# Attention and gated feed-forward on eight cores: down weights summed from the ring, first rows ahead of K's weights, a wait between GpSimd's sums

## The diff under test

Four edits. (1) All four plain units of down have their sums made by VectorE from the ring; GpSimd's load into `acc` and its five sums are gone, and `acc` gets its rows of x at j = 3 in sequence 0 too. (2) The load of K's weights waits for the first four tiles of rows; the copies of the three attention weights to scratch come behind the stores of groups 3, 4 and 5 of the gate and up sums; ScalarE issues the loads of rows 4 to 10 in other steps. (3) The tiles of rows whose reciprocal deviations are worked out together are grouped otherwise, and the first K and Q projections stand between them. (4) Each of GpSimd's five sums waits for the one before it.

```diff
-FROM_RING = (0, 1, 2)
-DN_PREP = {21: ((3, 0),), 22: ((3, 1),), 23: ((3, 2),), 24: ((3, 3),), 25: ((3, 4),)}
-GROUPS = ((0, 2), (2, 5), (5, 9), (9, 13), (13, 16))
+GROUPS = ((0, 2), (2, 4), (4, 8), (8, 11), (11, 16))
+FIRST_ROWS = {0: (), 1: (4, 5), 2: (6,), 3: (7, 8, 9, 10)}
# order(0)
-        o += [("B", 0), ("B", 1), ("G", 0), ("L", 0), ("L", 1), ("T", 0), ("B", 2), ("B", 3), ("B", 4), ("G", 1)]
-        o += [("L", 2), ("T", 1), ("L", 3), ("T", 2), ("L", 4), ("T", 3)]
-    o += [("K", 0, eb) for eb in range(4)] + [("Q", 0, eb) for eb in range(4)]
-        o += [("B", 5), ("B", 6), ("B", 7), ("B", 8), ("G", 2), ("L", 5), ("T", 4)]
-    ahead = {0: [("B", 9), ("B", 10)], 1: [("B", 11), ("B", 12)], 2: [("G", 3)], 4: [("B", 13), ("B", 14)], 5: [("B", 15)], 6: [("G", 4)]}
+        o += [("B", 0), ("B", 1), ("G", 0), ("L", 0), ("L", 1), ("T", 0), ("B", 2), ("B", 3), ("G", 1)]
+        o += [("L", 2), ("T", 1), ("L", 3), ("T", 2), ("T", 3)]
+        o += [("K", 0, 0), ("B", 4), ("K", 0, 1), ("B", 5), ("K", 0, 2), ("B", 6), ("K", 0, 3), ("B", 7), ("G", 2)]
+        o += [("Q", 0, 0), ("Q", 0, 1), ("Q", 0, 2), ("L", 4), ("Q", 0, 3), ("T", 4), ("L", 5), ("B", 8), ("B", 9), ("B", 10), ("G", 3)]
+    ahead = {1: [("B", 11), ("B", 12)], 2: [("B", 13)], 3: [("B", 14)], 4: [("B", 15), ("G", 4)]}
# SyncE, sequence 0
-                    for p in (0, 2, 1):
-                        q.wait_ge(*at(f"WQ{p}", 0))
-                        q.dma_start(out=scr_qkv[p], in_=h[...])
                     for idx in range(GU_FIRST):
                         gu_store(idx)
+                        if idx in (3, 4, 5):
+                            p = (0, 2, 1)[idx - 3]
+                            q.wait_ge(*at(f"WQ{p}", 0))
+                            q.dma_start(out=scr_qkv[p], in_=h[...])
...
-                        for o, k in DN_PREP.get(past[1], ()) if past is not None else ():
-                            if k == 0:
-                                dn_store_raw(o)
-                            dn_store(o, k)
# GpSimd
-            qkv_first(0)
...
+            g.wait_ge(*at("LX3", 0, 3))
+            qkv_first(0)
...
-                g.tensor_tensor(to[0], a11, a12, ALU.add)
-                g.tensor_tensor(to[2], a11, a22, ALU.add)
+                g.tensor_tensor(to[0], a11, a12, ALU.add).then_inc(*ev("gx", idx, 0))
+                g.wait_ge(*at("gx", idx, 0))
+                g.tensor_tensor(to[2], a11, a22, ALU.add).then_inc(*ev("gx", idx, 2))
+                g.wait_ge(*at("gx", idx, 2))
...
-            def cast_dn(o):
-                for C in range(4):
-                    g.wait_ge(*at(f"OS{C}", 0, 0))
...
-                        if s == 0:
-                            for o, k in DN_PREP.get(u, ()):
-                                if k == 0:
-                                    g.wait_ge(*at("RD0", o))
-                                add_dn(g, o, k)
...
-                        if s == 0 and u == 20:
-                            cast_dn(3)
# VectorE, down_plain(n)
-                        if n in FROM_RING and r == 0:
+                        if r == 0:
# ScalarE
-                            if s == 0 and hf == 1 and j == 9:
-                                dn_stored(a)
-                                for C in (C21, C22, C12, C11):
-                                    load_acc(s, hf, C)
-                            if j == 3 and s > 0:
+                            if j == 3 and (s > 0 or hf == 1):
```

More of the change, by code:

```diff
@@ L56 @@
 GU_FIRST = 18
-FROM_RING = (0, 1, 2)
-DN_PREP = {21: ((3, 0),), 22: ((3, 1),), 23: ((3, 2),), 24: ((3, 3),), 25: ((3, 4),)}
-DN_LAST = (("DS0", 3, 4), ("DS1", 3, 1), ("DS2", 3, 2), ("DS3", 3, 3))
 MAGIC = float(0x5F3759DF)
-GROUPS = ((0, 2), (2, 5), (5, 9), (9, 13), (13, 16))
+GROUPS = ((0, 2), (2, 4), (4, 8), (8, 11), (11, 16))
+FIRST_ROWS = {0: (), 1: (4, 5), 2: (6,), 3: (7, 8, 9, 10)}
 FIRST_DMA_T = 14
@@ L117, in order @@
     if s == 0:
-        o += [("B", 0), ("B", 1), ("G", 0), ("L", 0), ("L", 1), ("T", 0), ("B", 2), ("B", 3), ("B", 4), ("G", 1)]
-        o += [("L", 2), ("T", 1), ("L", 3), ("T", 2), ("L", 4), ("T", 3)]
-    o += [("K", 0, eb) for eb in range(4)] + [("Q", 0, eb) for eb in range(4)]
-    if s == 0:
-        o += [("B", 5), ("B", 6), ("B", 7), ("B", 8), ("G", 2), ("L", 5), ("T", 4)]
-    ahead = {0: [("B", 9), ("B", 10)], 1: [("B", 11), ("B", 12)], 2: [("G", 3)], 4: [("B", 13), ("B", 14)], 5: [("B", 15)], 6: [("G", 4)]}
+        o += [("B", 0), ("B", 1), ("G", 0), ("L", 0), ("L", 1), ("T", 0), ("B", 2), ("B", 3), ("G", 1)]
+        o += [("L", 2), ("T", 1), ("L", 3), ("T", 2), ("T", 3)]
+        o += [("K", 0, 0), ("B", 4), ("K", 0, 1), ("B", 5), ("K", 0, 2), ("B", 6), ("K", 0, 3), ("B", 7), ("G", 2)]
+        o += [("Q", 0, 0), ("Q", 0, 1), ("Q", 0, 2), ("L", 4), ("Q", 0, 3), ("T", 4), ("L", 5), ("B", 8), ("B", 9), ("B", 10), ("G", 3)]
+    else:
+        o += [("K", 0, eb) for eb in range(4)] + [("Q", 0, eb) for eb in range(4)]
+    ahead = {1: [("B", 11), ("B", 12)], 2: [("B", 13)], 3: [("B", 14)], 4: [("B", 15), ("G", 4)]}
     def score(x):
@@ L233, in build_program @@
                  "max", "nm", "ex", "rec", "bn", "pv", "gs", "nw", "gn", "ln0", "ln", "nrm", "stat", "xsum", "cp", "chain", "hm", "sil", "hp", "tsum",
-                 "add", "accb", "gp", "dp", "dr", "BL"]
-        for base, n in (("LX", 8), ("LR", 2), ("XT", 2), ("WQ", 3), ("WS", 3), ("WL", 3), ("RW", 3), ("GS", 3), ("RD", 1), ("DS", 4), ("DR", 2),
+                 "add", "accb", "gp", "gx", "dr", "BL"]
+        for base, n in (("LX", 8), ("LR", 2), ("XT", 2), ("WQ", 3), ("WS", 3), ("WL", 3), ("RW", 3), ("GS", 3), ("DS", 4), ("DR", 2),
                         ("WA", 2), ("WB", 2), ("NA", 2), ("NB", 2), ("XL", 4), ("OS", 4), ("PT", 2), ("AT", 2)):
@@ L323, in quarters_dn @@
         def quarters_dn(o):
-            if o in FROM_RING:
-                return [plain_w(o, k // 2)[:, (k % 2) * 1792:(k % 2 + 1) * 1792] for k in range(4)]
-            return [accb[:, k * 1792:(k + 1) * 1792] for k in range(4)]
+            return [plain_w(o, k // 2)[:, (k % 2) * 1792:(k % 2 + 1) * 1792] for k in range(4)]
         def sum_dn(o, k):
[L330 to L333, removed]
+            n = (5 * o + k) % 4
+            return tmpb[:, n * 2048: n * 2048 + 1792]
         def sem_dn(o, k):
-            return f"DS{(5 * FROM_RING.index(o) + k) % 4 if o in FROM_RING else k % 4}"
+            return f"DS{(5 * o + k) % 4}"
         def add_dn(e, o, k):
@@ L341, in add_dn @@
             a, b, op = ((a11, a12, ALU.add), (a21, a22, ALU.add), (a11, a22, ALU.add), (a21, a11, ALU.subtract), (a12, a22, ALU.subtract))[k]
-            e.tensor_tensor(sum_dn(o, k), a, b, op).then_inc(*ev("dr" if o in FROM_RING else "dp", o, k))
+            e.tensor_tensor(sum_dn(o, k), a, b, op).then_inc(*ev("dr", o, k))
         def row_ready(e, s, ti):
@@ L350, in ring_sums_stored @@
         def ring_sums_stored(e):
-            for g in range(5 * len(FROM_RING) - 4, 5 * len(FROM_RING)):
-                e.wait_ge(*at(f"DS{g % 4}", FROM_RING[g // 5], g % 5))
+            for n in range(16, 20):
+                e.wait_ge(*at(f"DS{n % 4}", n // 5, n % 5))
         def ring_stored(e, o):
@@ L364, in dn_stored @@
                 e.wait_ge(*at(f"DR{n}", 3))
-            for n in range(4):
-                e.wait_ge(*at(*DN_LAST[n]))
+            ring_sums_stored(e)
         def dma_t(s, i):
@@ L401, in unit_done @@
                     q.wait_ge(*at("dn", 0, 0, u - NQ, part, 1))
-                    if u - NQ in FROM_RING:
-                        ring_stored(q, u - NQ)
+                    ring_stored(q, u - NQ)
                 else:
@@ L425, in dn_store_raw @@
                 for n, k in ((0, 0), (1, 2)):
[L426 to L429, removed]
+                    q.wait_ge(*at(f"N{'AB'[n]}{slot_of(0, NQ + o)}", o))
                     q.dma_start(out=scr_dn[5 + n][:, o * 1792:(o + 1) * 1792], in_=quarters_dn(o)[k]).then_inc(*ev(f"DR{n}", o, by=16))
             def dn_store(o, k):
-                q.wait_ge(*at("dr" if o in FROM_RING else "dp", o, k))
+                q.wait_ge(*at("dr", o, k))
                 q.dma_start(out=scr_dn[k][:, o * 1792:(o + 1) * 1792], in_=sum_dn(o, k)).then_inc(*ev(sem_dn(o, k), o, k, by=16))
@@ L448, in sync_prog @@
                 if s == 0:
-                    for p in (0, 2, 1):
-                        q.wait_ge(*at(f"WQ{p}", 0))
-                        q.dma_start(out=scr_qkv[p], in_=h[:, 6144 + p * 4096: 6144 + (p + 1) * 4096]).then_inc(*ev(f"WS{p}", by=16))
                     for idx in range(GU_FIRST):
                         gu_store(idx)
+                        if idx in (3, 4, 5):
+                            p = (0, 2, 1)[idx - 3]
+                            q.wait_ge(*at(f"WQ{p}", 0))
+                            q.dma_start(out=scr_qkv[p], in_=h[:, 6144 + p * 4096: 6144 + (p + 1) * 4096]).then_inc(*ev(f"WS{p}", by=16))
                         if idx == GU_FIRST - 4:
@@ L476, in sync_prog @@
```

(34 more changed lines are left out.)

## The computation

```python
def reference(x, w_qkv, w_out, b_out, w_gate, w_up, w_down):   # x: 32 x 2048 x 1024 f32
    xn = layernorm(x)
    q, k, v = split(xn @ w_qkv.T)                              # inner size 512
    attn = softmax(causal(q @ k.T * 512 ** -0.5))
    a = (attn @ v) @ w_out.T + b_out
    g = xn @ (w_gate / 127).T                                  # w_gate, w_up, w_down: int32
    u = xn @ (w_up / 127).T                                    # hidden size 3072
    f = (silu(g) * u) @ (w_down / 127).T
    return x + a + f
```

## Baseline

| | before |
|---|---|
| median of 3 runs | 2589.91 us (2589.02 to 2590.94) |
| the profiled execution, its own time | 2570.95 us |
| span of its slowest core, core 5 | 2569.4 us (cores 2546.8 to 2569.4) |
| TensorE busy | 2464.4 us, 96% |
| VectorE, ScalarE, GpSimd busy | 58%, 30%, 25% |
| TensorE busy in 480 to 560 us, core 5 / 6 / 7 | 59.95 / 58.82 / 66.45 us |
| TensorE busy in 80 to 130 us, core 5 / 7 | 38.62 / 44.03 us |
| one of VectorE's 15 sums of down weights in 375 to 480 us | 1086 ns |

### Its profile

How to read it: one execution, slowest core, us unless ns; L and a number is a source line. 1 busy time by engine, 2 the same in 40 slices (tenths; PEclk the granted TensorE clock), 3 DMA queues, 4 the chain that set the end, 5 groups by cost and what they waited for, 6 DMA issues and landing times.

```text
span 2569.4 us, 36525 instructions; the slowest of 8 cores (2546.8 to 2569.4 us)
## 1 busy us (share of the span) xinstructions
PE 2464.4 (96%) x11689; PEld 1129.0 (44%) x11689; DVE 1482.8 (58%) x1794; ACT 778.1 (30%) x1164; POOL 645.5 (25%) x1164
## 2 busy tenths in 40 slices
PE   4798999979999999999999999999999999999999
PEld 2354444434444444444444444444444444444444
DVE  4635654346734366766754357767773436676675
ACT  3442242313224324124414323214522432401320
POOL 1882635232311012223311011223330101101110
PEclk9899999989999999999999999999999999999999
DMA  9887789776553554577573355568665356455544
GB/s 230 196 201 161 229 246 252 194 195 236 176 165 75 138 201 161 187 242 253 176 232 89 90 155 204 167 213 291 180 207 157 71 131 213 155 166 212 208 153 164
DMA packets 219257, 473.43 MB, mean 184 GB/s; under 512 B 138816, under 2 KB 147520, under 8 KB 196928
## 3 DMA queue, kind: packets, MB, share of 16 engines
q1 hardware_dynamic: 188096, 369.64, 46.5%
q10 hardware_dynamic: 15120, 76.55, 8.9%
q0 software_dynamic: 15856, 24.91, 7.2%
HBM read 392.43 MB, written 71.57 MB: 181 GB/s over the span
## 4 chain that ended last, share of the span: by engine, by line
PE 88%; DVE 4%; DMA 3%; issue 2%; ACT 2%; POOL 1%; ACTq 0%; DVEq 0%; POOLq 0%; SPq 0%
PE psP L774 24%; PE psS L774 18%; PE psP L873 11%; PE psS L873 10%; PE psP L726 8%; PE psS L694 4%; PE psP L733 4%; PE psP L705 3%; PE psP L902 2%; PE psS L902 1%; DMA acc<-w_out 1%; PE psS L705 1%; DVE tmp L1056 1%; DMA wr<-scr_dn 1%; DVE mx L1012 1%
## 5 line engine op out<-in xcount | busy, mean ns | idle before, releaser
L1056 DVE SCALAR_TENSOR_TENSOR tmp<-psP,tmp 128x1024 f32<-128x1024 f32 x288 | 352.7, 1225 | 358.7 <-PE psP L774 333.1
L774 PE MATMUL psS<-xs,wr 128*128 128x512 bf16 x2304 | 528.6, 379 | 5.4 <-ACT h L1239 5.4
L774 PE MATMUL psP<-xn,wr 128*128 128x512 bf16 x1536 | 367.9, 383 | 21.3 <-DMA wr<-scr_gu 13.9
L647 POOL TENSOR_TENSOR h<-tmp,sil 128x512 bf16<-128x512 f32 x96 | 111.0, 1156 | 1095.7 <-ACT sil L1274 1095.7
L1056 DVE SCALAR_TENSOR_TENSOR tmp<-psS,tmp 128x1024 f32<-128x1024 f32 x288 | 351.0, 1219 | 47.7 <-PE psS L774 45.0
L774 PE MATMUL psP<-xs,wr 128*128 128x512 bf16 x1536 | 364.0, 380 | 2.0 <-DVE xs L945 1.5
L774 PEld LDWEIGHTS psS<-xs,wr 128*128 128x128 bf16 x2304 | 225.2, 98 | 277.9 <-issue 6.8
L774 PEld LDWEIGHTS psP<-xn,wr 128*128 128x128 bf16 x1536 | 150.8, 98 | 205.9 <-issue 28.3
L774 PEld LDWEIGHTS psP<-xs,wr 128*128 128x128 bf16 x1536 | 150.7, 98 | 185.4 <-issue 6.1
L726 PE MATMUL psP<-xn,h 128*128 128x512 bf16 x1024 | 228.5, 382 | 2.3 <-ACT xn L1222 2.3
L1012 DVE TENSOR_REDUCE mx<-psS 128x1 f32<-128x128 f32 (+7 forms) x64 | 82.6, 1290 | 250.1 <-PE psS L696 250.1
(11 more groups left out here) (135 smaller groups left out, 2633.2 us busy)
## 6 DMA issues: line engine op xcount, KB each, us to landing
wr<-scr_gu SPq DMA_DIRECT2D x96, 1024.0 KB, 6.2
wr<-scr_dn SPq DMA_DIRECT2D x98, 896.0 KB, 4.9
wr<-scr_gu SPq DMA_DIRECT2D x96, 768.0 KB, 5.6
acc<-x_t ACTq DMA_DIRECT2D x32, 1024.0 KB, 11.8
out<-acc SPq DMA_DIRECT2D x30, 1024.0 KB, 8.3
xst<-x_in ACTq DMA_DIRECT2D x50, 512.0 KB, 5.6
h<-scr_qkv ACTq DMA_DIRECT2D x9, 1024.0 KB, 12.7
xs<-w_gu POOLq DMA_DIRECT2D x30, 256.0 KB, 7.7
```

Of the source, the lines that this page charges most:

```text
L647: g.tensor_tensor(hpart(0, j), t3[:, 512:1024], sil[:, 0:512], ALU.mult).then_inc(*ev("hp", s, hf, j, C11))
L774: m = t.matmul(ps[:, mat * 512:(mat + 1) * 512], wr[:, w0: w0 + 128], mov, start=(start and dc == 0), stop=(dc == 3), skip_group_check=not ...
L1056: v.scalar_tensor_tensor(dst, ps, sign * DEQ, other, ALU.mult, op).then_inc(*ev("chain", s, hf, j, key))
```

## Timing with the edit

Change in run time: -1.3%.

| | before | after |
|---|---|---|
| median | 2589.47 us (2581.51 to 2590.94, 4 runs) | 2553.76 us (2550.72 to 2561.1, 4 runs) |
| ratio after / before | | 0.987, 95% interval 0.9844 to 0.9895 |
| the profiled execution, its own time | 2570.95 us | 2561.1 us |
| span of its slowest core | 2569.4 us (core 5) | 2559.6 us (core 4) |
| mean of its eight spans | 2559.1 us | 2547.4 us |

The kernel is 35.7 us faster by the medians, but the two profiled executions lie only 9.9 us apart.

The account below looks back on a forecast made before the run. TensorE, 96% busy, was taken to bound the kernel; 18.5 us from two stops in sequence 0 plus 1 us in the first attention, 19.5 us in all, took 2589.9 to about 2570 us, range 2559 to 2583.

Parts of the forecast that it names:

- so 2589.9 becomes about 2570: Whole kernel: the forecast gain of 19.5 us taken from 2589.9 us, giving about 2570 us.
- Stops two and three gained, 18.5 us: Sequence 0, second half, units 20 to 22: TensorE's stops of 8.96 and 6.12 us go, plus 2 x 1.7 us.
- The stop behind the output stores: Sequence 0, second half: TensorE's first stop, 4.97 us, begins before the copy's load is issued, so it was expected to stay.
- the stop ahead of unit 22: TensorE's second stop, 8.96 us: gate and up weights land late, overlapped by the down weights' load; counted as gained.
- The first attention, 1 us gained: First attention of sequence 0: some 3 us to gain, added waits could take as much; 1 us counted.
- the 3 us: First attention: quad units need VectorE's sums at 217.31 us, which need GpSimd's last group; some 3 us left to gain.
- The 72 waits between GpSimd's sums: First attention: added waits of some 0.2 us each on GpSimd, which could take as much as the some 3 us.
- The sum of 19.5 us: Whole kernel: 18.5 us from the second and third stops plus 1 us from the first attention.
- The forecast danger: GpSimd finishing 14 us later, moved stores and x's early load bringing back 18.5 us of stops: 2604 us; slower, chance 0.05.

## Looking back

### Why the prediction was wrong in its number, and where its terms held

**The main cause of what the change gives.** It is the first edit. The kernel before with this edit alone gave a core 14.7 us on one chip (2542.8 for 2557.5 us) and 13.9 us on another, against 13.4 and 10.7 us of the whole change; the other three edits together gave nothing (2559.3 for 2557.5 us). In the second half of sequence 0 the copy of down weights into acc held GpSimd for 32.9 us and the queue with the next units' weights for 19.8 us; the twelve quad units (gate and up by Strassen's scheme) took 167.6 us in the mean of the cores and take 151.9 us without it. Of the 35.7 us between the two medians this explains 14. About 19 us is how far the median of the kernel before lay above its own profiled execution (2589.9 for 2570.95 us), and no run shows them to come from the change.

**The step that failed: "so 2589.9 becomes about 2570".** The terms were read from a profiled execution of 2570.95 us and taken from a median that was 19 us above it, as if the 19 us stood in both kernels. They did not: the changed kernel's profiled execution, 2561.1 us, is 7 us above its median of 2553.8 us and the longest of its four, and 2570.95 less the forecast 19.5 would have been 2551.5 us. What such an amount is made of was seen elsewhere: on a chip where the kernel before had a median of 2593.9 us, pairs of cores had stretches of some 160 us at a granted clock of 0.81. One that lay over the plain units of down cost 19 us there (120 us for 101) and the two cores 24 us in all; one that came after them, from 720 to 880 us, cost its core some 35 us. Cores spared by them spanned 2558.3 us, as on other chips. The four executions of the changed kernel beside the first median show none: every core's mean clock was 0.989 or more. That the executions of before at 2589 us held such stretches is inferred; their clocks by core were not recorded, so this cause stays open.

**Stops two and three gained, 18.5 us: right on the slowest core.** The prediction counted the second and third of TensorE's three stops, ahead of units 22 and 23, and the slow matmuls behind them. From the slowest core of one profiled execution to that of the other the quad units went from 172.3 to 154.1 us, 18.2 less; the mean core had smaller stops before and gained 15.7 us. The stop behind the output stores was forecast to stay and did, 6.42 us on the slowest core. As for the stop ahead of unit 22, put down to the traffic of the copy: with the copy made but read by nobody it was there on four of eight cores, 2.0 to 6.5 us, 16.7 us in all instead of 41.3 on the eight cores before, so the traffic is a part of it and the waits for the copy the larger one.

**The first attention, 1 us gained: right in the outcome, with both of its terms too small.** The prediction said that quad units can't start before GpSimd's last group is stored, and that this leaves some 3 us to gain. In the kernel before it was not yet so on the slowest core: VectorE's sums of xn, which wait for that store, stood right behind its last step of the attention. With the change the attention ended 14 us earlier, and then it was so: the first quad product started at 196.8 us in the mean, and the next one, which needs those sums, at 214.6 us instead of 214.7. The 72 waits between GpSimd's sums had been set against the 3 us. With the rest of the change and without these waits, that product began at 209.8 us, so 4.9 us were to be had, and a core took 2537.3 us, 20.2 less than before on that chip. The whole change was 13.4 us under before on another, so the waits give back about 7 us. At 0.18 us each they come to 13 us of GpSimd's time; its last sum began 5 us later for them (207.4 for 202.3 us), and GpSimd had become what everything waits for. That a larger gain and a larger cost cancel, and leave the forecast near, is luck. What the waits are good for showed too: a 128 x 3 operation of VectorE, held for 6.25 us by five sums in a row, was held for 0.93 us at most in the same chain. It only shortened a stage that then waits for GpSimd.

**Left out: where acc's rows of x are loaded.** The prediction named this move only as a danger. It gives 5.1 us: with the copy gone and the load at its old, late place a core took 2549.5 us, with the early load 2544.4. Late, eight biases in a row (5.0 us of ScalarE) stand ahead of the last activations and TensorE stops for 2.96 us before the second unit of down. That stop is gone, and still the program behind the quad units takes 2.3 us longer in the profiled executions, with stops for the last down weights of sequence 0 of up to 9.1 us (5.5 before); this also shows with the first edit alone, and its cause was not tried.

**The sum of 19.5 us.** Beside each other on a second chip, before and after differed by 18 to 19 us (ratio 0.9926, 0.9906 to 0.9946), near the forecast sum. The mean core gained only 10.7 to 13.4 us. The slowest core can gain more than the mean core, as the stops that went differed between cores, from 164.0 us of quad units on one to 173.9 us on another; that this makes the difference is argued and not shown. The agreement is in part luck, since 5 us that were left out stand against 5 us more for the waits and the longer rest of the program.

**The forecast danger** did not come: the added waits made GpSimd's last sum 3.3 us later than before (207.4 for 204.1 us in the mean) and not 14, and the stops ahead of units 22 and 23 did not return with the moved stores and the early rows of x.

**Whether the change makes such stretches rarer** stays open. On the third chip 28 of 32 cores of the changed kernel were free of them, 40 of 152 of the kernel before, and 30 of 80 with the first edit alone; on the second 74 of 96 and 139 of 184, no difference. The order of the runs was not varied.

### What to carry to other kernels

Before a sum is taken from a trace, set the profiled execution's time beside the timed median: where they lie 19 us apart, the baseline holds something that the rows don't show, and the change may escape it. When a wait is added to one engine for the sake of another, ask which of the two the next stage waits for; here the sums that were slowed by 0.18 us each were the ones that counted. A slow copy can cost most through whoever queues behind it: taking away the waits for it won back some 7 us, taking away its traffic as well some 2.

### What the runs showed of the hardware

In some executions the granted clock of some cores stands at 0.81 of full speed (between the two levels of 1.2 and 2.4 GHz) for some 160 us. In one execution of the changed kernel this fell in the plain units of sequence 0 (380 to 540 us), in one of the kernel with the late load of acc's rows in the first attention (0.78 to 0.81 in the window of 70 to 220 us on cores 2 to 7, 0.95 on cores 0 and 1): there the first quad product began at 227.5 us in the mean. It came for cores in pairs: in the first of these, 4 and 5 had 0.82 in the window of 380 to 500 us while 6 and 7 of the same die kept 0.99, though TensorE was as good as fully busy on all four (112.9 to 120.0 of the 120 us). By the Trainium skill's page "TensorE: Matmul & The Clock Gate", section "Seeing it yourself", a peak-current limiter takes a whole die to 13/16 of full speed. The level agrees, as 13/16 is 0.81; the reach does not, and the measurement decides.

A small operation of VectorE can wait for a whole burst of GpSimd: 6.25 us, from 0.6 us before the first of five sums of 1.14 us back to back to the end of the last, with no gap in which it came through; with a wait after each sum it came through after one, 0.93 us. By the Trainium skill's page "SBUF — State Buffer", section "SBUF: two separate sides", the two engines share a pair of ports that is locked for a whole instruction by the one that starts first. The 0.93 us agree with that; the 6.25 us span five instructions, more than one lock would hold.

The copy of the down weights, which turns integers into bf16 on its way, is 1.84 MB (counted as written) and took 33.46 us to its last landing. It held 34% of the 16 DMA engines' time in the window of 500 to 545 us (the queue's row there, kernel before):

```profile
q0 software_dynamic: 1088, 1.84, 34.4%
```
